# Graph attention on one core: the order of TensorE, ScalarE and VectorE work inside one group of eight edge tiles

## The edit

TensorE sums the logits of group g+2 between the second pair of group g and the turning of the maxima of group g+1, where they were between the third pair and the fourth. The first fill goes behind `turn_logits`, and the fill ahead of `turn_max` is dropped: three fills for a group, six matmuls for eight. ScalarE copies the logits of g+2 ahead of the exponentials of g+1. VectorE makes the one-hot of g+2 ahead of the scans of g+1.

```diff
 # TensorE
                 def group(g, b, turn):
                     g1, b1 = g + 1, (b + 1) % SETS
-                    keep_busy()
                     if exists(g1):
                         turn_logits(g1, b1)
+                    keep_busy()
                     pair_sums(g, b, 0)
                     keep_busy()
                     pair_sums(g, b, 1)
-                    keep_busy()
+                    if exists(g + 2):
+                        logit_sums(g + 2, (b + 2) % SETS, turn + (b + 2) // SETS)
                     if exists(g1):
                         turn_max(g1, b1)
                     pair_sums(g, b, 2)
-                    if exists(g + 2):
-                        logit_sums(g + 2, (b + 2) % SETS, turn + (b + 2) // SETS)
                     keep_busy()
                     pair_sums(g, b, 3)
 # ScalarE
+                    if exists(g + 2):
+                        copy_logits(g + 2, (b + 2) % SETS)
                     if exists(g + 1):
                         exps(g + 1, (b + 1) % SETS)
-                    copy_row(g, b, 4)
-                    copy_row(g, b, 5)
-                    if exists(g + 2):
-                        copy_logits(g + 2, (b + 2) % SETS)
-                    copy_row(g, b, 6)
-                    copy_row(g, b, 7)
+                    for j in range(4, GROUP):
+                        copy_row(g, b, j)
 # VectorE
-                    if exists(g1):
-                        scans(g1, b1, turn * 2 + (b + 1) // 2)
                     ns = tiles_of(g)
                     if exists(g + 2):
                         onehotT(g + 2, b + 2, turn * 2 + (b + 2) // 2)
+                    if exists(g1):
+                        scans(g1, b1, turn * 2 + (b + 1) // 2)
                     messages(g, b, 4)
```

## What the kernel has to compute

```python
def _gat_layer(x, src, dst, ea, et, ...):
    xs = (x @ Ws).reshape(N, H, C)
    alpha = a_i[dst] + a_j[src]
    alpha = alpha + <edge attribute and edge type terms>
    alpha = jnp.where(alpha >= 0, alpha, NEG_SLOPE * alpha)
    m = jax.ops.segment_max(alpha, dst, num_segments=N)
    e = jnp.exp(alpha - m[dst])
    s = jax.ops.segment_sum(e, dst, num_segments=N)
    alpha = e / (s[dst] + 1e-16)
    msg = xs[src] * alpha[:, :, None]
    out = jax.ops.segment_sum(msg, dst, num_segments=N).reshape(N, D)
    ...
```

## Baseline

| what | before |
|---|---|
| median of the runs | 8941.31 us (8940.38 to 8955.18) |
| the profiled execution's own time | 8943.65 us |
| its span in the profile | 8942.0 us |
| TensorE (PE) matmul busy | 6288.6 us (70%) |
| VectorE (DVE) busy | 4789.7 us (54%) |
| GpSimd (POOL) busy | 4599.6 us (51%) |
| ScalarE (ACT) busy | 1926.0 us (22%) |
| granted TensorE clock, mean of the execution | 0.747 |

### One profiled run, no edit

One profiled execution on the slowest core, in us unless ns is written; L12 is line 12 of the kernel. 1 busy time (PEld: TensorE's weight loads), 2 busy tenths in 40 slices (PEclk: granted clock), 3 DMA queues, 4 the chain that ended last, 5 costly groups with the idle time before them and its releaser, 6 DMA issues. The chain is left out here.

```text
span 8942.0 us, 114148 instructions
## 1 busy us (share of the span) xinstructions
PE 6288.6 (70%) x23568; PEld 4316.3 (48%) x23569; DVE 4789.7 (54%) x9732; ACT 1926.0 (22%) x6808; POOL 4599.6 (51%) x4186
## 2 busy tenths in 40 slices
PE   4548899967789999676777778955555666666650
PEld 2236666635566666355666644434444443443330
DVE  4337766666566767675444431134444644444438
ACT  0223333312333333121000011100000222222221
POOL 0036666610466666004777710047777288888880
PEclk7668887777888878675555559977777788888885
DMA  1384444311444434122111123333333366666665
GB/s 38 106 216 112 112 111 111 107 46 56 149 110 112 110 108 115 36 66 62 31 31 30 31 61 133 135 107 104 104 104 104 79 68 68 68 68 68 68 68 175
DMA packets 578153, 801.90 MB, mean 90 GB/s; under 512 B 100092, under 2 KB 453709, under 8 KB 576718
## 3 DMA queue, kind: packets, MB, share of 16 engines
q0 software_dynamic: 269760, 484.09, 27.2%
q1 hardware_dynamic: 281230, 290.19, 10.8%
q10 hardware_dynamic: 27092, 26.85, 1.2%
HBM read 545.48 MB, written 255.28 MB: 90 GB/s over the span
## 5 line engine op out<-in xcount | busy, mean ns | idle before, releaser
L609 POOL DMA_INDIRECT at_x<-table,at_idx x1664 | 1626.2, 977 | 1976.2 <-ACT at_idx L726 1009.1
L2279 POOL DMA_INDIRECT acc<-sc_rows,sc_idx x832 | 1353.3, 1627 | 298.4 <-DMA acc<-sc_rows,sc_idx 185.0
L684 PE MATMUL at_psO<-at_x,at_main 128*128 128x273 f32 x3328 | 1136.7, 471 | 244.9 <-DVE agg L875 240.2
L1679 POOL DMA_INDIRECT rel_x<-rel_table,rel_idx x832 | 793.0, 953 | 963.2 <-DVE rel_sums L1760 710.0
L1679 POOL DMA_INDIRECT conv_x<-conv_table,conv_idx x832 | 808.4, 972 | 767.0 <-DVE conv_msg L1763 513.7
L684 PEld LDWEIGHTS at_psO<-at_x,at_main 128*128 128x128 f32 x3328 | 709.0, 225 | 536.3 <-issue 378.6
L1732 PE MATMUL rel_psO<-rel_x,rel_hot 128*128 128x256 f32 x1664 | 607.6, 544 | 466.6 <-DMA rel_x<-rel_table,rel_idx 394.5
L2319 PE MATMUL sc_psR<-gated,sc_pick 128*128 x1664 | 593.9, 454 | 455.0 <-ACTq L2357 451.2
L875 DVE TENSOR_TENSOR agg<-agg,at_psO 128x273 f32 x1664 | 725.4, 436 | 246.1 <-DVE agg L875 166.5
L1732 PEld LDWEIGHTS rel_psO<-rel_x,rel_hot 128*128 128x128 f32 x1664 | 463.5, 285 | 611.1 <-issue 471.6
L765 ACT COPY at_row<-at_psO 1x273 f32<-1x273 f32 x1664 | 543.0, 374 | 599.7 <-PE at_psO L684 593.5
(11 more groups left out here) (412 smaller groups left out, 9192.8 us busy)
## 6 DMA issues: line engine op xcount, KB each, us to landing
at_place<-places SPq DMA_DIRECT2D x208, 256.0 KB
rel_table<-rt_rows SPq DMA_DIRECT2D x50, 1024.0 KB
at_x<-table,at_idx POOLq DMA_INDIRECT x1664
acc<-zeros ACTq DMA_DIRECT2D x4, 6553.5 KB, 63.1
la_t<-acc SPq DMA_DIRECT2D x40, 642.5 KB
conv_attr<-in_attr_T SPq DMA_DIRECT2D x832, 6.0 KB
conv_x<-conv_table,conv_idx POOLq DMA_INDIRECT x832
rel_x<-rel_table,rel_idx POOLq DMA_INDIRECT x832, 2.8
```

What stands on the lines that cost most here:

```text
L609: pool.indirect_dma_start(x[b][:, j, 0:TABW], None, d.table[0:NR, :], bass.IndirectOffsetOnAxis(ap=idx[b][:, j:j + 1], axis=0)).then_inc(x ...
L684: ins = nc.tensor.matmul(psO[j % BANKS][:, 0:AGG], main[b % 2][:, j, :], x[b][:, j, 0:AGG], start=True, stop=True)
L1679: pool.indirect_dma_start(x[b][:, j, 0:WIDE], None, table, bass.IndirectOffsetOnAxis(ap=idx[b][:, j:j + 1], axis=0)).then_inc(x_ready[b], 16)
L2279: pool.indirect_dma_start(d.acc[k][0:NR + P, :], bass.IndirectOffsetOnAxis(ap=idx[b][:, j:j + 1], axis=0), rows[b % 2][:, j, :], None, com ...
```

## Measured

The edit saved 4.6% of the run time.

The changed kernel takes 8515.26 us (median of 4 runs, 8510.64 to 8558.69) against 8940.84 us for the kernel before on the same chip: a ratio of 0.9535, 95% interval 0.950 to 0.957. The profiled execution took 8512.41 us, its span is 8510.7 us.

A forecast was written before the change was run, and what follows sets the result against it. It took TensorE and VectorE waiting for each other as the bound, with gathers as floor: 12.5 - 1.96 + 0.6, about 11.2 us a group; 1.35 us over 208 groups are 280 us, giving 8660 us, between 8500 and 8890.

The forecast's parts named there:

- The ring: Attention loop: TensorE waits for VectorE's adds before the third pair, VectorE for copied logits; neither saturated, 12.5 us a group.
- the 1.96 us at the slope: VectorE's average wait a group for the copied logits ahead of the slope; it should go with the sums moved.
- The wait at the shifts: Maxima are turned back only after the logit sums, so VectorE waits at the shifts: 0.6 us a group comes back.
- The floor: GpSimd's eight gathers of 0.978 us plus about 0.3 us issue between: 10.2 us a group, so little over 2 us can go.
- a help to TensorE: The change takes one fill off TensorE, two matmuls of 0.45 us.
- a risk to the clock: TensorE's granted clock, 0.84: filling the 1.78 us gap may keep it up, dropping a fill may lower it.
- worst case: Clock stays low, sums take 3.53 us or more before the maxima, longer shift wait: 12.9 us a group, about 9020 us; slower 0.12.

## Afterwards

### Why the prediction was right, and where a size was off

The prediction was 8660 us, between 8500 and 8890, and the kernel took 8515.26 us: faster as forecast, with a gain of 426 us where 280 us were forecast, and 15 us inside the lower end of the range.

**The main cause of the measured outcome** is that TensorE sums the logits in the gap in which it used to wait for VectorE's adds, and that VectorE makes the one-hot in time for it. VectorE's wait for the logits ahead of the slope fell from 125.7 us to 1.0 us in the stretch of 800 to 1600 us, 1.96 us a group; the whole gain is 2.05 us a group, 426.3 us between the first slope and the last. Moving the sums alone gave 8701.2 us against 8948.79 us before (0.972); making the one-hot early alone gave 8905.64 us (0.9965); with both, and the rest of the change, it is 8515.26 us. With VectorE's old order put back into the changed kernel it took 8738.69 us, no less than with the sums moved alone, so the rest of the change gave nothing without the early one-hot; whether ScalarE's new order adds something beside the two was not run. As far as these runs go, the two are worth more together than added up: the early one-hot does little while the sums stand behind the third pair, and the early sums without it make VectorE wait 0.89 us a group at the shifts.

**The ring.** The prediction saw TensorE and VectorE waiting for each other in a ring, TensorE for the adds ahead of the third pair and VectorE for the logits ahead of the slope, and the 1.96 us at the slope as the term to go. It went, with the sums moved alone already (to 4.2 us in 800 us). This step was right.

**The wait at the shifts was the term that was mis-sized.** The prediction let 0.6 us a group come back at the shifts, where VectorE subtracts the maxima that TensorE has turned back, because these are now turned behind the sums. It measured 4.9 / 77 = 0.06 us. The estimate had not followed VectorE's new order: with the one-hot ahead of the scans the sums begin earlier, and the turned maxima are there when VectorE comes to them. With VectorE's old order in the changed kernel the wait was 1.10 us a group. So 0.6 us was between what the two orders give, and the order that was in the diff gives nearly nothing.

**A term was left out.** VectorE's adds also waited for ScalarE to copy the rows out: 24.5 us in the 800 us before, 0.38 us a group. With the fourth pair no longer behind the sums that wait is 0.9 us in all; moving the sums alone had taken it to 2.1 us. VectorE's time in a group adds up as 559.22 / 64 = 8.74 us busy, (125.7 + 24.5) / 64 = 2.35 us of waits for others and 1.4 us of other gaps before; after, it is 670.96 / 77 = 8.71 us busy, (4.9 + 0.9) / 77 = 0.08 us of such waits and 1.6 us of other gaps. The 0.54 us that did not come back at the shifts and the 0.37 us here, less the 0.2 us of further gaps, are about 0.7 us a group, or 148 us over 208 groups; the kernel came out 145 us below the 8660.

**The floor.** The prediction took it to be GpSimd's eight gathers, at 10.2 us a group, and the group came down to 10.39 us. The number was near, and GpSimd is indeed full (796.2 of 800 us, gathers and the issue between them), but it is not the only bound. With seven gathers for eight, the eighth tile keeping earlier rows, the kernel took 8529.09 us, no less. That VectorE has its own bound at the same length was not foreseen, and that the range held at its lower end owes something to luck. With the dropped fill put back it took 8510.26 us at a clock of 0.94 for 0.86, no less either. What is left is VectorE, also with seven gathers: hardly any wait of it for another engine remains, only its own work, the 0.2 us between adds that follow each other, and about 0.6 us of issue ahead of the one-hot (44.5 / 76). That VectorE is a bound is read from its rows and from these two runs; no run changed VectorE's own work, so it is argued and not shown, and what the eight gathers would allow with a faster VectorE stays open. The Trainium skill says (Perfetto Trace Analysis, "Identifying the Most-Contended Engine") that for TensorE matmul busy time is no good measure of how near it is to its limit, and that for VectorE occupancy is. On TensorE the trace agrees: in 900 to 1100 us its matmuls show 191.19 of 200 us busy, and it could take two more matmuls a group at no cost in time, at a clock that rose. VectorE shows 166.72 of 200 us there, more than GpSimd's 151.10, and most of the rest is the gaps just named, which the busy share does not count.

**The fill and the clock.** The prediction counted the dropped fill (two of the matmuls whose output nothing reads) as a help to TensorE and as a risk to the clock, and its worst case, 9020 us, was a clock that stays low. Dropping the fill alone in the kernel before did take it to 9028.39 us, at a clock of 0.75 for 0.84 in the stretch of 900 to 1100 us: the risk was real, and the fill was no part of the gain. That this is close to 9020 us is chance, for there the wait grew at the slope, to 2.71 us a group, and the worst case had it at the shifts. In the changed kernel the risk did not come to pass: the clock is 0.86. That this is because the sums fill TensorE's gap is argued; with the sums in the gap, a fill less and VectorE's old order the clock was 0.81 in 800 to 1600 us, as in the kernel before, for 0.87 in the changed kernel. In one turn of the kernel before the 16 matmuls of the logit sums took 3.53 us at a granted clock of 0.50, with TensorE idle 1.78 us shortly before, and 1.95 us at 0.94 in the next, with an idle time of 0.56 us before. The Trainium skill describes such a gate (TensorE: Matmul & The Clock Gate, "What's actually happening"): half the clock unless the engine has been busy. The trace agrees: 0.50 is the lower level, and it came behind the longer idle time.

### What to carry to other kernels

Where two engines wait for each other in turn, look for the wait of one that ends with work that the other does late, and put that work into the other's own gap; then follow what the moved work needs, because here the sums moved alone gave 248 us, and putting the one-hot back to its late place in the changed kernel cost 223 us. Before pricing a removed filler matmul as time saved, see whether the engine sits idle behind it: here it was idle, and without the filler it ran at a lower clock. And name the next bound from waits rather than from a sum that comes out near: GpSimd and VectorE were both full at 10.4 us a group, and taking an eighth of the gathers away gave nothing, so relieving GpSimd alone was no gain.

### What was not expected of the hardware

Dropping two matmuls of about 0.45 us a group, whose output nothing reads, made the kernel slower by 0.8% (interval 0.5 to 1.1%); the granted clock fell from 0.84 to 0.75 in the stretch of 900 to 1100 us. In the changed kernel the same fill moved the clock from 0.86 to 0.94 and the time not at all.

A gather takes 0.95 us of GpSimd as a rule, and often longer where it runs beside VectorE's one-hot, as in this stretch of the timeline after:

```profile
1109.67 0.96 POOL L609 DMA_INDIRECT at_x<-table,at_idx  x1 [0.30 <-issue]
...
1110.57 0.75 DVE L823 TENSOR_SCALAR at_fullT<-at_place,pidx 128x1024 f32<-128x1024 bf16 x1 [0.61 <-issue]
...
1110.93 1.22 POOL L609 DMA_INDIRECT at_x<-table,at_idx  x1 [0.31 <-issue]
...
1112.45 0.96 POOL L609 DMA_INDIRECT at_x<-table,at_idx  x1 [0.30 <-issue]
```

The one that began while the one-hot ran took 1.22 us. In 800 to 1600 us of the kernel before, all 98 of the 513 gathers that took over 1 us overlapped the one-hot; in the kernel after 32 of 97 did not, so the one-hot is not the whole of it. The Trainium skill has GpSimd and some forms of VectorE instructions share an SBUF port and block each other (Advanced Engine Details and Errata, "VectorE Performance Modes"). The row fits that; whether the one-hot is of such a form no row shows, and no run here tested it.
